# Latent attention with fp32 probabilities and values in 64x64 diagonal products, and projections in three fp16 products

## The reference, cut to the layer that changes

A two-layer decoder with six stages. The change acts in the fourth, the latent attention of layer 1 (batch 128, sequence 64, width 128, 16 heads of latent size 64), followed by residual and layer norm.

## Time and profile before

| what | value |
|---|---|
| median time | 1917.53 us |
| time of the profiled execution, its span | 1919.62 us, 1917.9 us |
| TensorE busy, 1008 to 1056 us (inside the stage) | 43.97 of 48.00 us, granted clock 1.00 |
| VectorE, ScalarE, GpSimd busy there | 38.92, 28.57, 21.01 us |
| stage on TensorE | first values at 779.3 us, last at 1384.2 us |

### The profile page before, as it was taken

How to read it: one execution, slowest core, us unless ns; L and a number is a source line. 1 busy time by engine, 2 the same in 40 slices (tenths; PEclk the granted TensorE clock), 3 DMA queues, 4 the chain that set the end, 5 groups by cost and what they waited for, 6 DMA issues and landing times. The chain is left out here.

```text
span 1917.9 us, 41380 instructions
## 1 busy us (share of the span) xinstructions
PE 1448.2 (76%) x15285; PEld 979.6 (51%) x15285; DVE 1282.2 (67%) x3068; ACT 808.5 (42%) x1170; POOL 725.2 (38%) x635
## 2 busy tenths in 40 slices
PE   3898478888737444889889888888738777754997
PEld 1666335554436433466666566665524544533665
DVE  5898346767748432788778787887626767754675
ACT  1333155555401111555555555555415555521332
POOL 4577402224233120234454444444410224241565
PEclk9999789999955556999999999999968999966998
DMA  1122345555336103112122021120034556522232
GB/s 44 51 76 71 88 80 143 134 123 133 98 98 193 42 7 101 39 29 45 33 47 56 25 45 51 29 45 12 12 93 104 129 125 159 123 78 67 77 93 62
DMA packets 204945, 146.70 MB, mean 76 GB/s; under 512 B 18724, under 2 KB 177667, under 8 KB 204772
## 3 DMA queue, kind: packets, MB, share of 16 engines
q1 hardware_dynamic: 162660, 122.45, 25.4%
q10 hardware_dynamic: 41600, 20.97, 3.9%
q0 software_dynamic: 512, 0.85, 0.2%
HBM read 70.51 MB, written 26.74 MB: 51 GB/s over the span
## 5 line engine op out<-in xcount | busy, mean ns | idle before, releaser
L1930 POOL TENSOR_TENSOR l_attn_p_lo<-l_attn_prob,l_attn_p_hi 64x1024 f16<-64x1024 f32 x64 | 184.6, 2885 | 379.8 <-ACT l_attn_p_hi L2028 379.8
L538 DVE TRANSPOSE_TENSOR_REDUCE l_xattn_mt<-l_xattn_score 128x32 f32<-128x1024 f32 x128 | 159.0, 1242 | 106.5 <-PE l_xattn_score L692 105.1
L479 ACT ACTIVATE l_xattn_prob<-l_xattn_score 128x1024 f32<-128x1024 f32 x128 | 130.9, 1023 | 187.6 <-PE l_xattn_score L707 187.6
L2019 ACT ACTIVATE l_attn_prob<-l_attn_score 128x1024 f32<-128x1024 f32 x64 | 65.5, 1024 | 170.3 <-PE l_attn_score L2246 170.2
L2262 PE MATMUL l_attn_score<-l_attn_v_hi,l_attn_p_hi 128*128 128x65 f16 x896 | 91.2, 196 | 58.2 <-issue 48.7
L415 POOL TENSOR_SCALAR l_xattn_var_eps<-l_xattn_mv 128x8 f32<-128x8 f32 x16 | 9.8, 610 | 327.5 <-DVE l_xattn_mv L584 327.5
L2213 PE MATMUL l_attn_bank<-l_attn_wv,l_attn_xT 128*128 128x512 f32 x256 | 132.1, 598 | 1.9 <-issue 1.2
L2284 PE MATMUL l_attn_extra<-l_attn_wo,l_attn_oT 128*128 128x128 f32 x1024 | 129.4, 279 | 3.4 <-ACT l_attn_oT L2009 2.5
L2028 ACT ACTIVATE l_attn_p_hi<-l_attn_score 64x1024 f16<-64x1024 f32 x128 | 130.3, 1018 | 1.6
L2284 PEld LDWEIGHTS l_attn_extra<-l_attn_wo,l_attn_oT 128*128 128x128 f32 x1024 | 120.4, 192 | 19.1 <-issue 15.8
L2262 PEld LDWEIGHTS l_attn_score<-l_attn_v_hi,l_attn_p_hi 128*128 128x128 f16 x896 | 83.8, 98 | 66.2 <-issue 62.0
(11 more groups left out here) (355 smaller groups left out, 3822.0 us busy)
## 6 DMA issues: line engine op xcount, KB each, us to landing
q_st<-l_xattn_q_hi SPq DMA_DIRECT2D x128, 64.0 KB
k_st<-l_xattn_k_hi SPq DMA_DIRECT2D x32, 256.0 KB, 5.1
l_xattn_num<-l_xattn_av SPq DMA_DIRECT2D x32, 256.0 KB, 5.2
l_xattn_x_res<-after_l_attn ACTq DMA_DIRECT2D x16, 512.0 KB, 4.0
l_xattn_rec<-l_xattn_recs SPq DMA_DIRECT2D x64, 128.0 KB
after_l_xattn<-l_xattn_y SPq DMA_DIRECT2D x16, 512.0 KB, 6.7
l_ffn_x<-after_l_xattn SPq DMA_DIRECT2D x32, 256.0 KB, 2.8
l_xattn_x<-after_l_attn ACTq DMA_DIRECT2D x12, 512.0 KB
```

The source lines that it names most:

```text
L479: nc.scalar.activation(prob[:, t2, :], score[t2][:, :, :].rearrange("p a c -> p (a c)"), ACT.Exp)\
L538: nc.vector.tensor_reduce(mt[:, :], score[t2][:, :, :].rearrange("p a (c q) -> p (a c) q", q=32), AX.X, ALU.max, apply_transpose=True).the ...
L1930: nc.gpsimd.tensor_tensor(p_lo[64:128, t2, :, 1, :], prob[64:128, t2, :, :], p_hi[64:128, t2, :, 1, :], ALU.subtract).then_inc(p_lo1_ok, 1)
```

```diff
-            def low_prob(t, t2):
-                pool.wait_ge(p_hi_ok, 2 * t + 2)
-                nc.gpsimd.tensor_tensor(p_lo[64:128, t2, :, 1, :], prob[64:128, t2, :, :], p_hi[64:128, t2, :, 1, :],
-                                        ALU.subtract).then_inc(p_lo1_ok, 1)
...
                 nc.scalar.activation(prob[:, t2, :, :], s, ACT.Exp).then_inc(prob_ok, 1)
...
-                for b in range(2):
-                    own = slice(64 * b, 64 * b + 64)
-                    nc.scalar.activation(p_hi[own, t2, :, b, :], s[own], ACT.Exp).then_inc(p_hi_ok, 1)
...
+                if which == 0:
+                    dve.wait_ge(xT_hi_ok, 2 * n + h + 1)
+                    nc.vector.tensor_tensor(xT_lo[:, u, cols], bank[h][:, :], xT_hi[:, u, cols], ALU.subtract)\
+                      .then_inc(xT_lo_ok, 1)
...
-            def low_v(t, slot, k):
-                dve.wait_ge(v_hi_ok, 2 * t + k + 1)
-                nc.vector.tensor_tensor(v_lo[:, slot, 8 * k:8 * k + 8, 0:LATENT], ...
...
-                    nc.tensor.matmul(out[:, :], (wq_p, wk_p)[which - 1][:, :], xT[:, u, 512 * h:512 * h + 512],
-                                     start=True, stop=True).then_inc((q_ps, k_ps)[which - 1], 1)
+                    parts, cols = (wq_s, wk_s)[which - 1], slice(512 * h, 512 * h + 512)
+                    nc.tensor.matmul(out[:, :], parts[:, 0, :], xT_hi[:, u, cols], start=True, stop=False)
+                    nc.tensor.matmul(out[:, :], parts[:, 0, :], xT_lo[:, u, cols], start=False, stop=False)
+                    nc.tensor.matmul(out[:, :], parts[:, 1, :], xT_hi[:, u, cols], start=False, stop=True)\
+                      .then_inc((q_ps, k_ps)[which - 1], 1)
...
-                nc.tensor.matmul(bank[k][:, :], xT[:, u, P * r:P * r + P], wv[:, 512 * k:512 * k + 512],
-                                 start=True, stop=True).then_inc(v_ps, 1)
+                nc.tensor.matmul(bank[k][:, :], xT_hi[:, u, tok], wv_s[:, 0, cols], start=True, stop=False)
+                nc.tensor.matmul(bank[k][:, :], xT_hi[:, u, tok], wv_s[:, 1, cols], start=False, stop=False)
+                nc.tensor.matmul(bank[k][:, :], xT_lo[:, u, tok], wv_s[:, 0, cols], start=False, stop=True).then_inc(v_ps, 1)
...
-                pe.wait_ge(p_lo0_ok, t + 1)
-                pe.wait_ge(p_lo1_ok, t + 1)
-                pe.wait_ge(v_lo_ok, 2 * t + 2)
-                for g, heads in enumerate(HEADS_OF):
-                    if g == 2:
-                        pe.wait_ge(mc_done, maxima)
-                    out = values_of(t2, g)
-                    for j, h in enumerate(heads):
-                        hi = p_hi[:, t2, h, :, :].rearrange("p b q -> p (b q)")
-                        lo = p_lo[:, t2, h, :, :].rearrange("p b q -> p (b q)")
-                        nc.tensor.matmul(out[:, j, :], hi, v_hi[:, slot, h, :], start=True, stop=False)
-                        nc.tensor.matmul(out[:, j, :], hi, v_lo[:, slot, h, :], start=False, stop=False)
-                        ins = nc.tensor.matmul(out[:, j, :], lo, v_hi[:, slot, h, :], start=False, stop=True)
-                    ins.then_inc(av_done, 1)
+                pe.wait_ge(prob_ok, t + 1)
+                pe.wait_ge(v_ok, 2 * t + 2)
+                for first, second in ((0, 1), (1, 0), (2, 2)):
+                    if first == 2:
+                        pe.wait_ge(mc_done, maxima)
+                    for j in range(len(HEADS_OF[first])):
+                        for b, g in enumerate((first, second)):
+                            h, own = HEADS_OF[g].start + j, slice(64 * b, 64 * b + 64)
+                            ins = nc.tensor.matmul(values_of(t2, g)[own, j, :], prob[own, t2, h, :], v_sb[own, slot, h, :],
+                                                   start=True, stop=True)
+                ins.then_inc(av_done, 1)
```

More of the change, by code:

```diff
@@ L1720, in latent_attention @@
         wq_p, wk_p = sb("wq_p", [P, P]), sb("wk_p", [P, P])
-        wv = sb("wv", [P, H * LATENT])
+        wq_s, wk_s = sb("wq_s", [P, 2, P], F16), sb("wk_s", [P, 2, P], F16)
+        wv_s = sb("wv_s", [P, 2, H * LATENT], F16)
         wo = sb("wo", [P, WO_CHUNKS, P])
@@ L1726, in latent_attention @@
         x_sb = sb("x", [P, 2, T, P])
-        xT = sb("xT", [P, 2, GT])
+        xT_hi, xT_lo = (sb(n, [P, 2, GT], F16) for n in ("xT_hi", "xT_lo"))
         q_hi, q_lo, k_hi, k_lo = (sb(n, [P, GT], F16) for n in ("q_hi", "q_lo", "k_hi", "k_lo"))
         q_st, k_st = c.q_st, c.k_st
-        v_hi, v_lo = (sb(n, [P, 4, H, VCOLS], F16) for n in ("v_hi", "v_lo"))
+        v_sb = sb("v", [P, 4, H, VCOLS])
         prob = sb("prob", [P, 2, H, S])
-        p_hi, p_lo = (sb(n, [P, 2, H, 2, S], F16) for n in ("p_hi", "p_lo"))
         mt = sb("mt", [P, 32])
@@ L1757, in values_of @@
             return score[t2][:, g, 0:7 * VCOLS].rearrange("p (h d) -> p h d", d=VCOLS)
-        w_loaded, w_cols, b_ready, cleared = map(sem, ("w_loaded", "w_cols", "b_ready", "cleared"))
+        w_loaded, w_cols, b_ready, cleared, w_high = map(sem, ("w_loaded", "w_cols", "b_ready", "cleared", "w_high"))
         x_loaded, q_placed, k_placed, stored = map(sem2, ("x_loaded", "q_placed", "k_placed", "stored"))
@@ L1763, in latent_attention @@
             "xT_ps", "q_ps", "k_ps", "v_ps", "s_done", "mt_done", "low_done", "av_done", "ot_ps", "y_done"))
[L1764 to L1767, removed]
+        xT_hi_ok, q_hi_ok, k_hi_ok, v_ok, prob_ok, ot_sb = map(sem, (
+            "xT_hi_ok", "q_hi_ok", "k_hi_ok", "v_ok", "prob_ok", "ot_sb"))
+        xT_lo_ok, q_lo_ok, k_lo_ok, max_done, mc_done, lower_done = map(sem, (
+            "xT_lo_ok", "q_lo_ok", "k_lo_ok", "max_done", "mc_done", "lower_done"))
         recip_done, scaled, res_done, stat_done, mv_done = map(sem, (
@@ L1784, in latent_attention @@
             wk, wkT = y[:, 0, :, :], oT[:, :, :]
+            wv = o_sb[:, 0, :, :].rearrange("p h d -> p (h d)")
             bv_w = x_sb[:, 1, :, :]
@@ L1795, in _ @@
                     sp.dma_start(wk, w["Wk"].rearrange("i (c d) -> i c d", d=P)).then_inc(w_loaded, DMA)
-                    sp.dma_start(wv[:, :], w["Wv"]).then_inc(w_loaded, DMA)
+                    sp.dma_start(wv, w["Wv"]).then_inc(w_loaded, DMA)
                     sp.dma_start(wo[:, :, :], w["Wo"].rearrange("(c p) o -> p c o", p=P)).then_inc(w_loaded, DMA)
@@ L1813, in _ @@
                     nc.vector.memset(lower[:, :, :, :], 0.0).then_inc(cleared, 1)
[L1814 to L1817, removed]
+                    nc.vector.memset(v_sb[:, :, :, LATENT:VCOLS], 1.0).then_inc(cleared, 1)
                     nc.vector.memset(neg_half[:, :], -0.5).then_inc(cleared, 1)
@@ L1845, in _ @@
                     nc.vector.tensor_copy(bcol[:, :], score[1][:, 1, 0:2]).then_inc(b_ready, 1)
+                    for parts, whole in ((wq_s, wq_p[:, :]), (wk_s, wk_p[:, :]), (wv_s, wv)):
+                        nc.vector.tensor_copy(parts[:, 0, :], whole).then_inc(w_high, 1)
+                    dve.wait_ge(w_high, 3)
+                    for parts, whole in ((wq_s, wq_p[:, :]), (wk_s, wk_p[:, :]), (wv_s, wv)):
+                        nc.vector.tensor_tensor(parts[:, 1, :], whole, parts[:, 0, :], ALU.subtract).then_inc(w_high, 1)
                 @block.tensor
@@ L1956, in group @@
                 n = 2 * i + u
[L1957 to L1971, removed]
+                for half in range(2):
+                    bias_residual(n, i, u, half)
+                if positive(n):
+                    deviations(n - 1, 1 - u)
+                    layernorm(n - 1, 1 - u, range(T))
             run_groups(pool, group)
-            pool.wait_ge(p_lo1_ok, TILES)
             deviations(GROUPS - 1, 1)
@@ L1983, in item @@
                     act.wait_ge(xT_ps, 2 * n + h + 1)
-                    nc.scalar.activation(xT[:, u, cols], bank[h][:, :], ACT.Copy).then_inc(xT_sb, 1)
+                    nc.scalar.activation(xT_hi[:, u, cols], bank[h][:, :], ACT.Copy).then_inc(xT_hi_ok, 1)
                 elif which == 1:
@@ L1996, in item, with copy_v @@
                     nc.scalar.activation(k_hi[:, cols], bank[h][:, :], ACT.Identity, bias=bcol[:, 1:2]).then_inc(k_hi_ok, 1)
-            def high_v(t, slot, k):
+            def copy_v(t, slot, k):
                 act.wait_ge(v_ps, 2 * t + k + 1)
                 if positive(t - 3):
-                    act.wait_ge(av_done, 3 * (t - 3))
-                nc.scalar.activation(v_hi[:, slot, 8 * k:8 * k + 8, 0:LATENT],
-                                     bank[k][:, :].rearrange("p (h d) -> p h d", d=LATENT), ACT.Copy).then_inc(v_hi_ok, 1)
+                    act.wait_ge(av_done, t - 3)
+                nc.scalar.activation(v_sb[:, slot, 8 * k:8 * k + 8, 0:LATENT],
+                                     bank[k][:, :].rearrange("p (h d) -> p h d", d=LATENT), ACT.Copy).then_inc(v_ok, 1)
             def copy_oT(t, k):
@@ L2015, in exp @@
                 if positive(t - 1):
-                    act.wait_ge(p_lo0_ok, t - 1)
-                    act.wait_ge(p_lo1_ok, t - 1)
```

(88 more changed lines are left out.)

## The result

The kernel after takes 1855.29 us, the median of four runs (1852.11 to 1857.28), against 1915.72 us before: ratio 0.9698, 95% interval 0.9677 to 0.9718, so about 58 us less. The profiled executions span 1917.9 and 1852.2 us. Of that larger difference 7 us lie ahead of the changed stage, in work that the change doesn't touch: the first instruction of the stage starts at 718.54 us before and at 711.47 us after. From there to the first scores it takes 48.0 us before and 50.3 us after. Another 4 us lie behind the stage, also in work that the change doesn't touch.

A forecast was written before the change was run, and what follows sets the result against it. TensorE was taken to bound the stage, busy nine tenths of it. Wait -50, projections -34, values +22, uncovered scaling and weight splitting +13 summed to -49 us: 1869 us, range 1840 to 1968 us.

The forecast's parts named there:

- The wait ahead of the values: TensorE's idle time before the first value product, until GpSimd's difference ends: 58.2 us over the stage, 50 taken as saved.
- The value products: Per tile, 64 instructions for 32 fp32 products replace 48 fp16 products: about 1.8 us for 1.47, adding 22 us.
- The way to a slower kernel: In the value products, weight loads of the array's two halves do not overlap: 3.5 us per tile, time near 1970 us.
- The projections: V projections of 512 columns as three 16-bit products: 0.80 us for 1.02 in fp32, about 34 us saved in all.
- uncovered scaling: Scaling that the next scores wait for, partly uncovered by shorter projections: an estimated 10 us added.
- splitting the weights: Splitting of the weights, put at 3 us added.
- slower case: Outcome of a kernel slower than before, chance 0.30; without overlap of the halves' weight loads, near 1970 us.

## Why the prediction was right

The main cause of the 58 us: TensorE stopped waiting ahead of the values for GpSimd's low-order half of the probabilities. With that one operation cut short in the kernel before, and nothing else changed, the time fell from 1913 to 1847 us, and the idle time ahead of the values from 58 us to 2. The change takes that wait away, pays part of it back in longer value products, and gets part from shorter projections.

- **The wait ahead of the values.** The prediction took 50 of the 58 us of idle time as saved. The whole wait went: the stretch that holds the values took 2.64 us per tile before, and 1.72 us with the difference cut short, 59 us over 64 tiles. In 44 of the 48 tiles that waited, the first value product started 0.10 us after GpSimd's difference ended, while VectorE's half had been ready for 2.09 us. No other wait filled the gap: with the difference cut short the values' stretch stood at 1.72 us in the mean of all tiles, and it had been 1.73 in the tiles without a wait.
- **The value products.** They were put at 1.8 us per tile for 1.47, +22 us, on the condition that the two halves of the array overlap. They do: two instructions, one of each half, every 58 ns, or 29 each where 28 were foreseen. The size was too small all the same: with the first pair and the last the products take 2.01 us, and the stretch of the values is 2.25 us for 1.72, +34 us.
- **The way to a slower kernel.** Without overlap the prediction named 55 ns and 1970 us. With the same products ordered half by half the kernel took 1920 us, 64 more than the changed kernel and slightly more than the kernel before (ratio 1.0036). So the condition was the right one. The price of an instruction was right as well: neighbours in the same half come 58 ns apart. That the run cost 64 us, and not the 101 by which 1970 stands above the forecast, is because its halves still overlap at five borders in each tile, so that the mean is 49 ns. By an estimate from the 58 ns, 64 instructions with no overlap would take 3.7 us per tile for 2.0, about 110 us more than the changed kernel; no run has that order. The Trainium skill ("TensorE: Matmul & The Clock Gate", Part 3, "The mechanism") says that a weight load overlaps matmuls in flight only when their row groups differ. These two runs agree in so far as two neighbours in different row groups start 7 ns apart and two in the same one 58.
- **The projections.** -34 us of TensorE's work and +10 us of uncovered scaling were foreseen, -24 together. Between the kernel with the fp32 values alone and the changed kernel the rest of a tile, outside the values' stretch, went from 6.71 to 6.33 us, 24 us, though the times give 15 to 20. The wait for scaling grew from 8.5 us in the kernel before to 16.7 us. The gain depends on the other one: the new projections alone, with GpSimd's wait still there, made the kernel 0.4% slower (1922 us), since TensorE only reached its waits earlier and the new differences loaded VectorE.
- **What the sum left out.** Some 12 us more came from the rest of the tile as VectorE, ScalarE and GpSimd lost work: 6.71 us with the fp32 values alone for 6.89 before. Of it 5 us are the wait for VectorE's residual ahead of the turning of the maxima, all in the two of every eight tiles that also project the next queries and keys (the rest of those fell from 8.2 to 7.8 us). About 2 us are a shorter wait for the scaled outputs and 1 us a wait for V's low part; some 4 us were not traced.
- **The sum.** -59 + 34 - 24 - 12, and +2 for splitting the weights (+3 foreseen), is -59 us; measured were -58 by the ratio and -60 by the medians. The traces close less well: the whole stage, its preparation included, is 54 us shorter in them, because the first tile and one rest near the middle, which the means per tile leave out, became longer by 3 us, and the means are counted for 64 tiles. The forecast of -49 was right in sign and mechanism. Its two largest misses, the values (12 us short) and the unlisted relief (12 us), cancelled each other by luck, and the last 9 us are the part of the wait that it had held back. The range from 1840 to 1968 us took in most of the slower case as well, so it says little that the time lies in it; the measured waits and stretches say that the path was right.

## What to carry to other kernels

Idle time just ahead of a block of products on a busy TensorE is worth its full length only if no other wait stands behind it; shortening the suspected operation on the other engine shows that before anything is rebuilt, and here it gave more than the whole change (66 us). Shortening work on an engine that waits in a loop gave nothing here until the loop was cut: the new projections alone made the kernel 0.4% slower, and behind the cut they were worth 15 to 24 us. Where small products use a part of the array, alternate the parts: here the order of two loops moved the kernel by 64 us.

## What the runs showed of the hardware

Fp32 products of 64x64 by 65 columns are two instructions each. In one half of the rows and columns an instruction starts every 58 ns (55 to 61 in the traces), whether the opposite half is at work or not: with the halves alternating, each pair starts 7 ns apart and the next pair 58 ns after it. With the products of one half listed ahead of those of the other, the first of the other half start while the last three of the first half are still to start, out of the program's order.

Weight loads of the full height overlap products too, though both use all rows. The fp32 output products of the kernel before, from its timeline:

```profile
1159.93 1.86 PEld L2284 LDWEIGHTS l_attn_extra<-l_attn_wo,l_attn_oT 128*128 128x128 f32 x16
1160.04 1.95 PE L2284 MATMUL l_attn_extra<-l_attn_wo,l_attn_oT 128*128 128x128 f32 x16
```

The 16 loads are busy for 1.86 us without a break, and all 16 products are done within the same 1.95 us, so the products run beside the next loads. The sentence of the Trainium skill cited above, taken alone, would put them one after another; here the measurement decides. The same section of the Trainium skill ("TensorE: Matmul & The Clock Gate", Part 3, "The mechanism") also lets a load into a background weight buffer go ahead of matmuls in flight; no run here shows whether these loads do that.

VectorE's product for the lowered maxima, which no text above speaks of, became faster though it was not changed. The kernel before:

```profile
L2092 DVE TENSOR_TENSOR l_attn_lower<-l_attn_mc,neg_own 64x1024 bf16<-64x1024 bf16 x64 | 71.6, 1119 | 2.2
```

with GpSimd's difference cut to one head:

```profile
L2092 DVE TENSOR_TENSOR l_attn_lower<-l_attn_mc,neg_own 64x1024 bf16<-64x1024 bf16 x64 | 47.5, 743 | 2.2
```

and the kernel after:

```profile
L2070 DVE TENSOR_TENSOR l_attn_lower<-l_attn_mc,neg_own 64x1024 bf16<-64x1024 bf16 x63 | 43.1, 683 | 2.1
```

The mean of the same operation goes from 1119 to 743 and 683 ns as GpSimd works less beside it. Single tiles show how. In the kernel before:

```profile
1151.11 3.15 POOL L1930 TENSOR_TENSOR l_attn_p_lo<-l_attn_prob,l_attn_p_hi 64x1024 f16<-64x1024 f32 x1 [4.24 <-ACT l_attn_p_hi L2028]
1153.51 1.30 DVE L2092 TENSOR_TENSOR l_attn_lower<-l_attn_mc,neg_own 64x1024 bf16<-64x1024 bf16 x1
```

VectorE's product ends 0.55 us after GpSimd's difference. It does so, by 0.54 to 0.57 us, in all 47 tiles in which it starts while that difference runs; in 16 of the other 17 it takes 0.68 us. It works the other way round too: GpSimd's difference takes 2.13 us where it starts first, and 3.1 to 3.2 in the 48 tiles where VectorE's difference of 1.22 us has started just ahead of it. So of these two engines the later one is held up until the earlier one is nearly done. This fits a port that the two share, which the Trainium skill names ("SBUF — State Buffer", "SBUF: two separate sides"); that a port is the cause no run here shows.
